# The order of ScalarE's turn in an edge-pipelined graph transformer

**Profiler page.** How to read it: one execution, slowest core, us unless ns; L and a number is a source line. 1 busy time by engine, 2 the same in 40 slices (tenths; PEclk the granted TensorE clock), 3 DMA queues, 4 the chain that set the end, 5 groups by cost and what they waited for, 6 DMA issues and landing times.

```text
span 2725.1 us, 44605 instructions
## 1 busy us (share of the span) xinstructions
PE 1718.2 (63%) x9046; PEld 1404.3 (52%) x9046; DVE 1645.0 (60%) x3881; ACT 966.1 (35%) x1628; POOL 1843.0 (68%) x1910
## 2 busy tenths in 40 slices
PE   1663367666766676666477376767667666667564
PEld 0331356555655565656344265656556556556353
DVE  5322376766666666767456377666666666766464
ACT  0331243333334333433255243433333343333231
POOL 5666777777777777776434777777777777777342
PEclk9986677766776776677689677666677776767655
DMA  5854788887878787887244688888888887887310
GB/s 120 222 161 129 222 249 248 249 235 230 251 231 243 225 256 230 243 237 214 62 164 195 198 252 256 236 238 252 238 234 251 246 236 235 255 236 226 99 24 12
DMA packets 635408, 568.37 MB, mean 209 GB/s; under 512 B 105589, under 2 KB 561981, under 8 KB 628806
## 3 DMA queue, kind: packets, MB, share of 16 engines
q0 software_dynamic: 92896, 268.20, 33.2%
q1 hardware_dynamic: 258008, 152.27, 19.9%
q10 hardware_dynamic: 284250, 145.56, 18.5%
HBM read 391.49 MB, written 190.83 MB: 214 GB/s over the span
## 4 chain that ended last, share of the span: by engine, by line
PE 39%; ACTq 18%; issue 16%; ACT 9%; SPq 5%; POOL 5%; DVE 4%; DMA 4%; POOLq 0%; DVEq 0%
PE ps L1035 19%; ACTq L1240 8%; PE ps L989 7%; ACTq L1241 7%; ACT small L1229 4%; ACT small L1271 3%; ACTq L1276 3%; PE ps L890 2%; PE ps L1020 2%; SPq L607 2%; SPq L608 2%; PE ps L1021 2%; PE ps L1010 2%; PE ps L870 1%; POOL x_slots L685 1%
## 5 line engine op out<-in xcount | busy, mean ns | idle before, releaser
L753 POOL DMA_INDIRECT big<-line_table,slot_idx x1568 | 1505.3, 960 | 505.0 <-issue 464.4
L1035 PE MATMUL ps<-big 128*128 128x136 f32 x3136 | 656.5, 391 | 6.8 <-DVE big L1705 3.3
L1035 PEld LDWEIGHTS ps<-big 128*128 128x128 f32 x3136 | 623.9, 293 | 51.3 <-issue 50.0
L989 PE MATMUL ps<-big,small 128*128 128x128 f32 x3136 | 538.7, 325 | 99.7 <-DMA big<-q_table 67.9
L989 PEld LDWEIGHTS ps<-big,small 128*128 128x128 f32 x3136 | 464.8, 228 | 116.3 <-issue 79.6
L1229 ACT ACTIVATE small<-small,part_minus 128x1024 f32<-128x1024 bf16 x196 | 223.5, 1140 | 701.6 <-issue 657.4
L1705 DVE TENSOR_TENSOR big<-big,ps 128x512 f32<-128x512 f32 x392 | 243.1, 682 | 284.4 <-ACT small L1253 279.2
L1271 ACT ACTIVATE small<-ps 128x408 f32<-128x408 f32 x588 | 266.0, 471 | 373.3 <-PE ps L1035 370.1
L1010 PE MATMUL ps<-ident,small 128*128 128x128 f32 x98 | 46.2, 472 | 523.7 <-ACT small L1246 494.0
L1659 DVE TENSOR_TENSOR big<-big,ps 128x512 f32<-128x512 f32 x392 | 265.0, 676 | 77.7 <-PE ps L989 63.6
L1010 PEld LDWEIGHTS ps<-ident,small 128*128 128x128 f32 x98 | 17.7, 181 | 542.4 <-ACT small L1246 511.5
(11 more groups left out here) (238 smaller groups left out, 1770.5 us busy)
## 6 DMA issues: line engine op xcount, KB each, us to landing
row_table<-small ACTq DMA_DIRECT2D x196, 408.0 KB
big<-q_table SPq DMA_DIRECT2D x1078, 64.0 KB
small<-rel_rows SPq DMA_DIRECT2D x98, 512.0 KB
big<-q_table ACTq DMA_DIRECT2D x490, 64.0 KB
row_table<-small ACTq DMA_DIRECT2D x98, 272.0 KB
big<-line_table,slot_idx POOLq DMA_INDIRECT x1568
small<-reset_rows SPq DMA_DIRECT2D x196, 64.0 KB
small<-row_table SPq DMA_DIRECT2D x196, 8.5 KB
```

The costliest lines, as they stand in the source:

```text
L753: pool.indirect_dma_start(out=lines[:, e.b, t, :], out_offset=None, in_=line_table, in_offset=bass.IndirectOffsetOnAxis(ap=slot_idx[e.b][: ...
L989: mm = pe.matmul(bank(j % 2, P, t % QT * P, (t % QT + 1) * P), spread[:, t, :], window[e.u][:, t, :], start=True, stop=True)
L1035: mm = pe.matmul(bank(2 + (UNITS * e.r + unit) % BANKS, P, at, at + SUMS), hot[e.u][:, t, :], lines[:, e.b, t, AT_SUMS:LINE], start=True, ...
```

**Old kernel.**

- time, median of 3 runs: 2718.8 us (2717.51 to 2721.25)
- profiled execution: its time, its span: 2726.9 us, 2725.1 us
- PE, PEld busy: 1718.2 us (63%), 1404.3 us (52%)
- DVE, ACT, POOL busy: 1645.0 us (60%), 966.1 us (35%), 1843.0 us (68%)
- chain that ended last: PE 39%; ACTq 18%; issue 16%; ACT 9%; SPq 5%; POOL 5%
- Square of a half (L1229): x196, mean 1140 ns
- Relu of a half (L1232): x196, mean 1057 ns
- evacuation of sums (L1271): x588, mean 471 ns

**Computes.**

```python
def gt_layer(x, src, dst, ntype, etype, Wk, Wq, Wv, Wa, pri, Watt, Wmsg, skip, g, b):
    k = typed_linear(x, ntype, Wk); q = ...; v = ...
    k_j, q_i, v_j = (k[src], q[dst], v[src])
    a = (rel_apply(k_j, etype, Watt) * q_i).sum(-1) * pri[:, etype].T / SQRT_D
    amax = jax.ops.segment_max(a, dst, num_segments=n)
    ex = jnp.exp(a - amax[dst])
    den = jax.ops.segment_sum(ex, dst, num_segments=n)
    agg = segment_sum((ex / (den[dst] + 1e-16))[..., None] * rel_apply(v_j, etype, Wmsg), dst)
    out = silu(typed_linear(agg, ntype, Wa))
    ...
```

**Change tried.** In ACT's turn of the edge stage, the exponential and the probability copies of group g-2 go directly behind the window loads, before the first half of the transposed one-hots. The second half goes to the end of the turn, behind the evacuations of the sums.

```diff
                 def turn(g, i):
                     e, d = group(g, i), group(g - 2, i)
                     windows_loaded(l, e, g == 1)
-                    onehots_transposed(l, e, 0)
                     if g >= 2:
                         exponentials(l, d)
                         probabilities_copied(l, d)
-                    onehots_transposed(l, e, 1)
+                    onehots_transposed(l, e, 0)
                     if g >= 3:
                         firsts_stored(l, group(g - 3, i))
                     if g >= 2:
                         sums_stored(l, d)
+                    onehots_transposed(l, e, 1)
```

**After the run.** Slower: a run takes 20.1% more time than it did.

The changed kernel takes 3265.45 us (median of 4 runs, 3261.93 to 3270.9) beside 2720.03 us for the kernel before (median of 4 runs). The ratio is 1.2008, with a 95% interval of 1.1987 to 1.2029: slower by 545 us. The forecast of a large slowdown holds, but its range of 3270 to 3520 us missed the time by 4.6 us at its lower end.

A forecast was written before the change was run, and what follows sets the result against it. POOL's gathers were taken to bound the kernel before at 20.1 us a turn, a loop through SyncE's queue after. 27.6 against 20.2 us, 7.4 us in 94 turns, is 696 us: 3415 us, range 3270 to 3520 us.

The forecast's parts named there:

- The exponential's part: In ScalarE's edge turn: the exponential comes about 2.2 us earlier, but ScalarE's next turn starts 2.3 us later, giving it back.
- POOL's bound: In the edge stages: 16 gathers of 0.96 us with 0.30 us between them pace the kernel at 20.1 us a turn.
- The turn after: Edge-stage turn of the changed kernel, set by the loop through SyncE's queue: taken as 27.6 us.
- The full sum of the rows of before: Loop from sums' start through evacuations, Relu, ranks, windows and end rows to the next sums: 28.4 us.
- The turn before: Edge-stage turn of the unchanged kernel, taken as 20.2 us.
- The first leg of the loop: From the sums' start through evacuations, store, Square and Relu to SyncE's issue of the ranks: 11.4 us.
- The last leg: From SyncE's issue of the end rows to the start of the sums' matmuls: 3.1 us.
- the sum with the fast windows: The same loop with SyncE issuing windows at 0.87 us each, as fast as ScalarE: about 26.5 us a turn.
- The rival of the forecast: Edge stages: faster transfers and issue let SyncE make up the delay, POOL's 20.1 us stays; 2710 us, faster's chance 0.02.

**Why the prediction was right in its mechanism and wrong in its size.**

**What costs, as forecast.** The main cause is that the second half of the one-hots, put behind the evacuations, closes a loop from one group's sums to the next group's through SyncE's program order. SyncE opens its turn with the load of the relative ranks, the input of the one-hots, into the buffer that this half frees. The loads of the slots, of eleven windows of the query table and of the end rows stand behind it, and the next group's sums wait for the end rows. Each leg shows in the trace of one turn: 12.2 us from the sums' start through the evacuations and the half to the ranks, 12.2 us from ranks to end rows, 3.1 us until the sums start; the medians over 75 turns are 12.1, 12.2 and 2.7 us. The wait of the sums for the end rows over the kernel is 660.8 us after; all idle time before the sums was 6.8 us before. With that half alone behind the evacuations the kernel took 3261.78 us, the same as the whole change. With the whole change and SyncE's ranks moved to the end of its turn it took 2687.25 us. With the whole change and the end rows behind six windows instead of eleven it took 2872.78 us (one run), 4.5 us less a turn.

**The exponential's part.** It was said that it comes some 2.2 us earlier and that ScalarE's later turn gives this back, so that it buys nothing. It bought nothing, but for another reason. The PE's wait for it fell from 494.0 to 337.2 us, 1.6 us for each of the 98 groups; with the second half alone moved it rose to 552.8 us, so only about 0.6 us a group is given back. The rest doesn't reach the time because the PE then waits for the end rows instead, which come last. Moved alone it is worth 29.6 us: 2692.3 against 2721.9 us. The trace shows where this gain comes from: one turn in six of the kernel before is long (below), and in it the PE waits for the exponential up to 12.2 us while the end rows are there, so that POOL, which in ordinary turns goes from gather to gather, has to wait for the sums, up to 4.7 us. POOL's waits for the sums in the kernel before, and with the exponential alone moved (us in total, times, longest):

```profile
POOL big L753 <- PE ps L1035: 32.8, 51, 4.7
```

```profile
POOL big L753 <- PE ps L1035: 9.5, 31, 0.3
```

The difference, 23 us, is most of the 29.6.

**POOL's bound, as forecast.** Sixteen gathers, put at 20.1 us, paced the ordinary turns before, with 0.30 us between one and the next; after, POOL's idle time before its gathers grew by 539.3 us (505.0 to 1044.3), with the same busy time.

**What missed: the size of the turn after.** The forecast was 27.6 us after less 20.2 us before, 7.4 us in 94 turns, 696 us. Taken over all 47 turns between the first and the last ranks of a layer, the turn was 20.5 and 20.3 us before and 26.2 us in both layers after: 5.8 us in 94 turns, 547 us. The missing 149 us are two terms of the sum.

- The turn after, put at 27.6 us, was 26.2 us: some 130 us. First, the windows. The full sum of the rows of before was 28.4 us; with windows issued at 0.87 us each it was put at 26.5 us, and 27.6 us was taken between them. Eleven windows took 9.6 us in the median turn after and 11.4 us before, so they came at full speed, and over 30 turns in the middle of each layer the turn was 26.8 us, within 0.3 us of the 26.5: this is 75 us of the 130. Second, all 94 turns were counted at full length. The second turn of each layer took 11.5 and 11.8 us in both kernels, and the third to the sixth took 19.3 to 25.1 us in the slow one: this is the other 55 us.
- The turn before, put at 20.2 us, was 20.4 us: some 20 us. It was read from POOL's gathers in ordinary turns. With the exponential alone moved, POOL waits for sums at most 0.3 us at a time and the turn is still 20.3 us; and in the kernel before one turn in six takes 23.5 to 26.6 us.

The first leg of the loop was a little longer than the 11.4 us of the sum, 12.1 us in the median. The sums take 7.7 us from first to last matmul in the mean of 75 turns before and 7.8 us after; the turn that the forecast read, at 7.5 us, was a short one. The last leg gave 0.4 us back, 2.7 us for 3.1.

The range was too high mainly for the second reason. Even the sum with the fast windows, 6.3 us in 94 turns, would have given 3311 us, inside the range; its lower end, 5.9 us in 94 turns, left no room for the 55 us of the short first turns. The rival of the forecast, that issue becomes so much faster that the delay is made up, had the right direction, but 1.8 us a turn is far from enough.

The faster windows go with less traffic. The stretches in which SP issues windows, first two of the kernel before, then two of the kernel after (bounds, length, busy time and instructions of PE, PEld, DVE, ACT, POOL, granted clock, DMA share, GB/s):

```profile
1962.00:1973.50 11.50, 8.65 (x53) 7.98 (x52) 7.43 (x25) 2.36 (x6) 8.76 (x10) 0.80 0.97 297
2002.40:2014.70 12.30, 6.87 (x50) 6.20 (x49) 8.44 (x26) 3.93 (x7) 9.44 (x10) 0.92 1.03 313
```

```profile
2322.50:2332.10 9.60, 2.60 (x11) 2.04 (x11) 8.67 (x14) 2.73 (x5) 7.46 (x8) 0.50 0.81 249
2349.70:2359.20 9.50, 2.60 (x11) 2.04 (x11) 8.20 (x14) 2.73 (x5) 7.37 (x8) 0.51 0.86 260
```

The transfer engines were 97 to 103% busy before and 81 to 86% after. That issue slows down because of their load is argued from this, and was not tried by itself.

The clock was a small term. The granted clock over the sums was 0.61 in one turn before (2018.3 to 2025.8) and 0.56 in one after (2308.4 to 2316.7). In the 8.4 us ahead of the latter, while the PE stood idle, it was 0.50, the lower of the two levels, 1.2 of 2.4 GHz. The stretches of the kernel after (the third holds 7.6 us of idle PE and then the start of the next sums):

```profile
2308.00:2316.00 8.00, 7.53 (x32) 6.70 (x33) 0.00 (x0) 2.18 (x5) 1.89 (x2) 0.52 0.23 69
2316.00:2328.00 12.00, 7.14 (x46) 5.84 (x44) 9.82 (x28) 5.75 (x10) 9.11 (x10) 0.77 0.90 266
2328.00:2336.00 8.00, 0.39 (x2) 0.40 (x2) 4.03 (x7) 0.00 (x0) 4.30 (x5) 0.50 0.55 159
```

The Trainium skill, "TensorE: Matmul & The Clock Gate", section "Loop structure matters more than you think", warns that a wait for a transfer ahead of matmuls leaves TensorE cold, so that they run at the lower clock. This trace agrees, with a wait of 8.37 us and 0.52 from 2308 to 2316, over most of the sums behind it. It costs little here: over the whole kernel the sums were busy for 13.1 us more, 0.13 us for each group.

**What to carry to other kernels.**

When work is put later in one engine's turn, ask first which semaphore counts it and which engine waits for that in order: what hurts is often not the reader of the data but the loads that a queue holds behind a wait for a free buffer. Write the legs of such a loop as a sum (here sums, evacuations, one-hots, ranks, windows, end rows) and compare it with the turn's bound, taken as a mean over many turns and not from one. A wait for a buffer to come free belongs behind the loads that are urgent: SyncE's ranks moved to the end of its turn made this kernel 578 us faster than the slow one. It is also 1.3% faster than the kernel before, but 1.1% is what the exponential's move brings alone.

**What the runs showed of the hardware that was not expected.**

One turn in six is long in the kernel before, though all do the same work. The timeline of ACT there, at an ordinary turn's end and at a long one's (last store of the sums, then the first window of the next turn):

```profile
1019.03 0.38 ACTq L1276 DMA_DIRECT2D row_table<-small  x1
1020.52 1.74 ACTq L1241 DMA_DIRECT2D big<-q_table  x2
```

```profile
1039.15 0.38 ACTq L1276 DMA_DIRECT2D row_table<-small  x1
1047.04 2.19 ACTq L1241 DMA_DIRECT2D big<-q_table  x3
```

Between store and window there are 1.1 us in the one and 7.5 us in the other, with nothing shown in between. Over the kernel before, the gap is 6.5 to 8.8 us in the first layer and 5.0 to 5.9 us in the second, six times in each. The program has six turns in one pass of its loop and goes through it seven times in each layer, so the gap falls where the loop jumps back. The kernel with the exponential alone moved has it too (store issued by 776.71, window at 783.73), and so has the kernel after, where from the end of the Relu at 1240.2 to the first window at 1246.65 it is hidden by the wait for the end rows.

The Trainium skill, "Runtime: NRT & Kernel Launch", section "Instruction fetch mechanics", says that a taken branch to instructions outside the small window that an engine holds forces a fetch before it can go on. That would fit one gap in each pass. No run here took the loop away or changed its length, so the cause of the gap stays open.
